# Routing work of a mixture-of-experts layer cut into other pieces between the output tiles

### What is the reference?

```python
def _L0_attn_ref(x, Wq, Wk, Wv, Wo, bo):        # 16 heads of 64, energy over heads only
    q = (x @ Wq).reshape(N, S, HEADS, HEAD_DIM)
    k = (x @ Wk).reshape(N, S, HEADS, HEAD_DIM)
    v = (x @ Wv).reshape(N, S, HEADS, HEAD_DIM)
    ...
    energy = jnp.einsum('nahd,nbhd->nab', q, k)
    attention = jax.nn.softmax(energy / np.sqrt(HEAD_DIM), axis=2)
    out = jnp.einsum('nab,nbsd->nasd', attention, v)
    out = out.reshape(N, S, HID)
    return out @ Wo + bo

def _L0_ffn_ref(x, gate_W, gate_b, expert_W, expert_b):
    B, S, D, E, K = (4, 2048, 1024, 8, 2)
    EPS, W_THRES, TEMP = (0.0001, 0.1, 1.0)
    scores = jnp.maximum((x @ gate_W + gate_b) / TEMP, EPS)
    p = jax.nn.softmax(scores, axis=-1)
    _, topk_idx = jax.lax.top_k(p, K)
    topk_mask = jax.nn.one_hot(topk_idx, E, dtype=p.dtype).sum(-2) > 0
    w = jnp.maximum(p, W_THRES)
    w_gather = jnp.take_along_axis(w, topk_idx, axis=-1)
    w = w / jax.lax.stop_gradient(w_gather.sum(-1, keepdims=True))
    comb = jnp.where(topk_mask, w, jnp.zeros_like(w))
    y = jnp.einsum('bsd,edf->bsef', x, expert_W) + expert_b
    return jnp.einsum('bsef,bse->bsf', y, comb) / K

mod = (_silu(c) @ wmod).reshape(16, 6, 1, -1)   # sa, ca, ga, sb, cb, gb; ga, gb clipped
x = x + ga * _L0_attn_ref(_layernorm(x) * (1 + ca) + sa, ...)
x = x + gb * _L0_ffn_ref(_layernorm(x) * (1 + cb) + sb, ...)
```

### What was edited?

VectorE's choice is split: `choose` ends with the mask of the two chosen experts, and the new `weigh` computes the weights. For the first sequence the choice moves from behind output tile 17 to behind 18, the weights follow behind 19, the placing behind 20, the one-hots behind 21 to 24 and the last step behind 26. TensorE takes the ranks at the head of iteration 20 and two tables at the end of each of iterations 22 to 25, so each pair of tables stands one iteration behind the VectorE tile with its one-hots, where it stood two behind. For the second sequence the same pieces move up: weights, placing and the first one-hots all stand behind the first combine. LEAD goes from 12 to 10, so that two of the first sequence's expert tiles move back into the mixed part of the order.

```diff
--- before.py
+++ after.py
@@ -28,7 +28,7 @@
 NJ = 2 * NT + NEXP - 1
 
 
-LEAD = 12
+LEAD = 10
 ORDER = ([(0, j) for j in range(LEAD)]
          + [o[1:] for o in sorted(
              [((2 * (j - LEAD) + 1) / (2 * (NJ - LEAD)), 0, j) for j in range(LEAD, NJ)]
@@ -744,6 +744,8 @@
             if 5 <= v < 13:
                 fold(1, v - 5)
         for a in range(NU + 3):
+            if a == 20:
+                ranks(0)
             if a < NU:
                 output(a)
             if 2 <= a < NT + 2:
@@ -752,11 +754,9 @@
                 turn2(a - 2)
             if 3 <= a:
                 gate(a - 3)
-            if a == 19:
-                ranks(0)
-            if 21 <= a < 25:
-                table(0, 2 * (a - 21))
-                table(0, 2 * (a - 21) + 1)
+            if 22 <= a < 26:
+                table(0, 2 * (a - 22))
+                table(0, 2 * (a - 22) + 1)
         ev = point(0)
         pieces = [piece(ev, w) for w in range(16)]
         turn3(0)
@@ -766,11 +766,11 @@
             ev2, nxt = expert(i, pieces)
             give_back(ev, pieces)
             ev, pieces = ev2, nxt
-            if i == 1:
+            if i == 0:
                 ranks(1)
-            elif 3 <= i < 7:
-                table(1, 2 * (i - 3))
-                table(1, 2 * (i - 3) + 1)
+            elif i < 5:
+                table(1, 2 * (i - 1))
+                table(1, 2 * (i - 1) + 1)
 
 
     def dve(v):
@@ -986,6 +986,11 @@
             v.wait_ge(v_rt, b + 9)
             v.tensor_scalar(r.M, r.K, 1.5, None, ALU.is_lt).then_inc(v_rt, 1)
 
+        def weigh(n):
+
+            b = RT * n
+            r = RTS[n]
+            v.wait_ge(v_rt, b + RT_M)
             v.wait_ge(s_gx, n + 1)
             v.reduce_sum(r.m, r.P, axis=AX.X).then_inc(v_rt, 1)
             v.wait_ge(v_rt, b + 11)
@@ -1154,25 +1159,28 @@
             gate_weights(n)
         for i in range(NU):
             out_tile(i)
-            if i == 17:
+            if i == 18:
                 choose(0)
-            if i == 18:
+            if i == 19:
+                weigh(0)
+            if i == 20:
                 place(0)
-            if 19 <= i < 23:
-                onehot(0, 2 * (i - 19))
-                onehot(0, 2 * (i - 19) + 1)
-            if i == 24:
+            if 21 <= i < 25:
+                onehot(0, 2 * (i - 21))
+                onehot(0, 2 * (i - 21) + 1)
+            if i == 26:
                 finish(0)
         out_factors(NU - 1)
         choose(1)
         for i in range(NI):
             combine(i)
-            if i == 1:
+            if i == 0:
+                weigh(1)
                 place(1)
-            elif 2 <= i < 6:
-                onehot(1, 2 * (i - 2))
-                onehot(1, 2 * (i - 2) + 1)
-            elif i == 6:
+            if i < 4:
+                onehot(1, 2 * i)
+                onehot(1, 2 * i + 1)
+            elif i == 4:
                 finish(1)
 
 
@@ -1302,7 +1310,7 @@
         for a in range(NU + 2):
             if 2 <= a < NT + 2:
                 values(1, a - 2)
-            if a == 18:
+            if a == 19:
                 gate_exps(0)
             if a < NU:
                 x1_std(a)
```

### What did one profiled run look like?

One profiled execution on the slowest core, in us unless ns is written; L12 is line 12 of the kernel. 1 busy time (PEld: TensorE's weight loads), 2 busy tenths in 40 slices (PEclk: granted clock), 3 DMA queues, 4 the chain that ended last, 5 costly groups with the idle time before them and its releaser, 6 DMA issues.

```text
span 1078.4 us, 16729 instructions; the slowest of 8 cores (1070.2 to 1078.4 us)
## 1 busy us (share of the span) xinstructions
PE 882.1 (82%) x5264; PEld 425.5 (39%) x5264; DVE 442.9 (41%) x763; ACT 470.9 (44%) x998; POOL 217.4 (20%) x182
## 2 busy tenths in 40 slices
PE   3636478899999998999476965998899999999992
PEld 0113244455544343444233423553344434443441
DVE  1468867921213623434565345642122222222221
ACT  3112133432345445565312235454565656655660
POOL 0100000000000000000000200333564446445642
PEclk9667699999999999999778886899999999999997
DMA  8899722366492399645994981555998889987986
GB/s 256 190 234 211 154 81 92 105 116 95 64 153 44 51 215 236 212 147 164 187 209 163 199 280 69 99 110 115 176 169 161 164 153 170 172 159 146 182 160 99
DMA packets 58697, 166.14 MB, mean 154 GB/s; under 512 B 7660, under 2 KB 7660, under 8 KB 58616
## 3 DMA queue, kind: packets, MB, share of 16 engines
q0 software_dynamic: 35536, 95.01, 52.5%
q1 hardware_dynamic: 23080, 70.06, 19.6%
HBM read 131.06 MB, written 67.64 MB: 184 GB/s over the span
## 4 chain that ended last, share of the span: by engine, by line
DMA 40%; PE 34%; issue 10%; DVE 8%; ACT 4%; SPq 2%; POOL 1%; DVEq 0%; POOLq 0%; ACTq 0%
DMA out<-ysb,idx 29%; PE psC L514 5%; DMA xo<-x 4%; PE psC L579 3%; PE psB L596 3%; PE psA L579 3%; PE psA L596 2%; DMA out<-xo 2%; PE psA L447 2%; DMA WM<-wmod 2%; PE psB L579 2%; DMA xb<-x 2%; DVE lnst L843 2%; SPq L1452 1%; PE psT L610 1%
## 5 line engine op out<-in xcount | busy, mean ns | idle before, releaser
L1357 POOL DMA_INDIRECT out<-ysb,idx x78 | 122.0, 1564 | 223.2 <-DMA out<-ysb,idx 131.3
L1322 ACT ACTIVATE hgT<-psC,shift,scale 128x128 bf16<-128x128 bf16 x312 | 113.3, 468 | 84.1 <-PE psC L672 84.1
L1322 ACT ACTIVATE hgT<-psT,shift,scale 128x128 bf16<-128x128 bf16 x312 | 113.2, 467 | 82.2 <-PE psT L672 78.1
L692 PE MATMUL psA<-EXP,hgT 128*128 x624 | 145.7, 388 | 4.0 <-issue 3.6
L692 PE MATMUL psB<-EXP,hgT 128*128 x624 | 144.4, 385 | 0.7 <-issue 0.2
L1122 DVE SCALAR_TENSOR_TENSOR ysb<-psB,wsl,gb 128x1024 f32<-128x1024 f32 x39 | 50.1, 1284 | 137.6 <-PE psB L697 126.1
L1122 DVE SCALAR_TENSOR_TENSOR ysb<-psA,wsl,gb 128x1024 f32<-128x1024 f32 x39 | 50.1, 1284 | 131.4 <-PE psA L697 118.2
L692 PEld LDWEIGHTS psA<-EXP,hgT 128*128 128x128 bf16 x624 | 60.8, 100 | 72.5 <-issue 10.6
L692 PEld LDWEIGHTS psB<-EXP,hgT 128*128 128x128 bf16 x624 | 60.5, 99 | 68.7 <-issue 6.6
L1343 POOL DMA_INDIRECT hg<-h2scr,idx x78 | 77.1, 988 | 21.0 <-issue 20.5
L610 PE MATMUL psT<-id,h2b 128*128 128x128 bf16 x256 | 21.9, 235 | 55.9 <-ACT h2T L1268 55.9
(11 more groups left out here) (228 smaller groups left out, 1292.9 us busy)
## 6 DMA issues: line engine op xcount, KB each, us to landing
xb<-x SPq DMA_DIRECT2D x32, 512.0 KB, 4.3
xo<-x SPq DMA_DIRECT2D x32, 512.0 KB, 5.7
EXP<-expw POOLq DMA_DIRECT2D x8, 2048.0 KB, 35.1
out<-xo SPq DMA_DIRECT2D x32, 512.0 KB, 6.4
WM<-wmod SPq DMA_DIRECT2D x16, 512.0 KB, 19.1
h2scr<-h2b SPq DMA_DIRECT2D x32, 256.0 KB, 5.9
WMB<-wmod POOLq DMA_DIRECT2D x2, 2048.0 KB, 30.4
WM<-wmod POOLq DMA_DIRECT2D x2, 2048.0 KB, 23.9
```

The costliest lines, as they stand in the source:

```text
L692: t.matmul(halves(y)[h], hgT[i % 3][:, k, :], pieces[w][0], start=(k == 0), stop=False)
L1322: m = s.activation(hgT[i % 3][:, k, :], psH[i % 2][:, 128 * k:128 * k + 128], AF.Identity, bias=shift[:, k, n:n + 1], scale=scale[:, k, n: ...
L1357: g.indirect_dma_start(dout[n], bass.IndirectOffsetOnAxis(idx[n][:, j:j + 1], 0), ysb[i % NYS], None, compute_op=ALU.add).then_inc(d_y[n], 16)
```

### How long did it take before?

| | |
|---|---|
| median of 3 runs | 1083.37 us (1080.21 to 1083.56) |
| profiled execution | 1080.03 us; span of the slowest core 1078.4 us |
| PE busy | 882.1 us, 82% of the span |
| DVE busy | 442.9 us, 41% |
| ACT busy | 470.9 us, 44% |
| POOL busy | 217.4 us, 20% |
| chain that ended last | DMA 40%, PE 34%, issue 10%, DVE 8% |

### What was predicted before the run?

Between 514 and 605 us VectorE and TensorE's order of waits were taken as the bound. From 1083.4 us, minus 16 us at the front (20 less 4 for transfers) and minus 1 us in the expert stage gave 1066 us, range 1056 to 1077 us.

### What happened to the run time?

The kernel now needs 1.6% less time.

The changed kernel takes 1064.32 us (median of 4 runs, 1063.67 to 1066.08) against 1083.37 us; the ratio is 0.984, with a 95% interval of 0.982 to 0.986. On another chip it took 1061.23 us, again at a ratio of 0.984 (0.980 to 0.988).

A forecast was written before the change was run, and what follows sets the result against it.

The forecast's parts named there:

- a front: Output tiles with the first sequence's routing: waits removed give 20 us, transfers take 4 us off, minus 16 us.
- an expert stage: From the last output tile's add to the end: later second scatter against two leading tiles fewer, net taken as minus 1 us.
- some 5 us at the ranks and 1 us for the weights: TensorE's waits for the first sequence's choice and weights, in place of 15.5 us of idling behind the choice.
- Behind the placing: TensorE's wait behind the first sequence's placing: some 4 to 5 us stay of 7.
- waits for tables: One-hots on VectorE: taking tables close behind them removes 14.7 us of waits, about 9 us of which were exposed.
- The split and place of the choice: First sequence's routing at the front: shorter TensorE waits behind choice and placing, 9 + 2 us in the sum.
- What is handed back behind tile 25: Front: tiles already wait 14.4 us for x and expert 7's load meets later tiles, so 4 us comes off.
- the second scatter leaves later: Expert stage: second sequence's early pieces stand before the second combine, so the second scatter leaves some 7 us later.
- two leading tiles fewer: Expert stage: LEAD = 10 takes about 10 us out of the chain of serial scatters.
- held by the serial scatters of the leading tiles: Expert stage: serial scatters were the hold anyway; TensorE's waits end with a queued gather, 3.61 us at the largest.
- The strongest way to end slower: Tiles 19 to 31 paced by x and expert weights, late second scatter adding 7 us: 1090 us; slower by over 0.3%, chance 0.06.

The follow-up runs named there:

- second run of the whole change: The whole change repeated on another chip, against the kernel before: 1061.23 us, ratio 0.984 (0.980 to 0.988).

### Why was the prediction right, and which terms were off?

The forecast was 1066 us, the kernel took 1064.32 us. Its reasons were a front (the output tiles with the first sequence's routing) that gives 20 us and hands 4 back to transfers, and an expert stage whose losses and gains nearly cancel.

**The main cause is the front: the first sequence's routing no longer stops the output tiles.** With that part alone, and the second sequence's routing and LEAD as before, the kernel ran at a ratio of 0.985 (0.977 to 0.992), the same as the whole change with 0.984 (0.982 to 0.986). From the add of output tile 17 to that of tile 31 it took 119.3 us against 134.4 us (mean of 8 cores).

**Which waits fell was forecast rightly.** VectorE's choice had begun after 6.08 us of waiting for the last gate matmul, and TensorE idled 15.48 us behind it; the forecast was some 5 us at the ranks and 1 us for the weights instead, and the trace shows 4.86 us and 1.63 us. Behind the placing it was 7.11 us, forecast 4 to 5 us, measured 4.29 us. Of VectorE's 14.7 us of waits for tables about 9 us were taken to be exposed; with the tables put back two iterations behind their one-hots, and all else of the front kept, the waits returned (15.1 us) and the stretch from tile 17 to 25 grew from 73.4 to 80.9 us, with 6.1 us of it left at the last add. So this term is 6 to 7.5 us and not 9. The split and place of the choice, forecast at 11 us, leave 9.0 us at the last add, across two chips. The stretch from 17 to 25 went from 93.8 us to 74.1 us (73.1 to 73.4 us in two other runs): 20 us, as summed.

**The 20 us are a net of two larger terms, of which the forecast had one.** In that stretch VectorE's waits for TensorE fell by 29.2 us, from 34.0 to 4.8 us (mean of 8 cores), and 9.9 us of waits for x came in, where there had been none. The forecast put all that transfers hand back at 4 us and behind this stretch. Its discount, 9 us for 14.7 us of table waits, stood in for them without naming them: with the table waits back, waits for x in the stretch were 1.7 us. The weights of three other experts are being loaded there; that these loads are the reason is likely and was not tested.

**What is handed back behind tile 25 was sized too small, and its cause is shown only in part.** Forecast 4 us, measured 6.1 us: the six tiles from 25 to 31 take 46.8 us where they took 40.7 us. Only 2.6 us of it are longer waits for x (16.5 against 13.9 us, mean of 8 cores). The forecast's reason was that expert 7's load, 2 MB which can be loaded only once the routing's tables are done, now meets later tiles. It does, from 4.6 us ahead of tile 25's add to 11.7 us behind it on one core. With that load left out the six tiles took 36.6 us against 47.5 us on the same chip, so it costs 10.9 us in the changed kernel; but it met output tiles in the kernel before as well, and what it cost there was not measured. So the front came out at -13.5 us, forecast -16 us. The Trainium skill, DMA: Bandwidth & Descriptors, section "Issuing engines are not separate DMA queues", says that transfers from different engines run on the same 16 DMA engines and interleave. The trace agrees: the load is issued by GpSimd, the loads of x by SyncE, and without the one, waits for the other fell from 17.6 to 8.8 us on one core.

**The expert stage nearly cancelled, and both terms had the right sign.** That the second scatter leaves later was priced at 7 us; measured 8.2 us (15.2 against 7.0 us behind the first), and 10.8 us by the 13th scatter. With the second sequence's early pieces but 12 leading tiles the kernel was no faster than before (ratio 0.998, 0.994 to 1.002), and the stage took 442.1 us against 430.4 us with the old places, so the early pieces cost 11.7 us. That two leading tiles fewer take about 10 us out was priced rightly: with the old places, LEAD = 10 brought the stage from 430.4 to 420.6 us, 9.8 us. With both, the stage takes 429.6 us: forecast -1 us, measured -0.8 us against the run with the first sequence's part alone. So with 10 leading tiles the early pieces cost 9.0 us. Against the kernel before it is -3.8 us; 3.0 us of these are also in the run whose expert stage is that of before (433.4 against 430.4 us). That run was on another chip, and this remainder has no cause shown.

**That the total fell within 2 us is partly luck.** The front gave 2.5 us less than forecast, and the expert stage 2.8 us more, 3.0 us of which have no cause shown. The early pieces cost 11.7 us at 12 leading tiles, where 7 us were priced.

**A reason that was incomplete.** The forecast said that this stage was held by the serial scatters of the leading tiles. The runs show why that delay is never absorbed: from the second sequence's first scatter to the last one it is 309 to 314 us in every kernel that was profiled, so what delays that one scatter, whether leading tiles, late routing pieces or a late table, moves the end by about as much. The forecast had this only for the two terms that it priced. Whether the serial scatters or TensorE, which idles only 10 to 16 us in that stretch, would hold it if the other were shorter is open.

**The strongest way to end slower did not come.** It had the output tiles paced by transfers, so that the front gives nothing, and the late scatter in full. The second half is true. The first is half true: tiles wait 29.1 us for x on one core after the change, 12.9 us before, but only on top of tiles that are much closer together.

### What carries over to other kernels?

Work that is woven between the tiles of a pipeline should be cut so that no piece stands between a result and the engine that waits for it for longer than that engine has other work, and a consumer should be placed where its input is just done and its buffer is needed next: here one iteration later cost 6 to 7.5 us. Before moving such work earlier, find the event that the end follows (here the first scatter of the longer serial chain), and put nothing ahead of it that it doesn't need; here the early routing of the second sequence gave away 9.0 of the 9.8 us that the shorter lead had won, and leaving it where it was would have been better by as much in the expert stage. When a stage gets faster, price the transfers that it will now meet.

### What was not expected of the hardware?

TensorE's idling had a second price here beyond the wait. On core 0 the pair of tables that follows TensorE's 9.97 us of idling takes 3.67 us, the next pair 2.01 us. The windows of core 0 after show the granted clock over each pair (columns: busy us and instructions of PE, PEld, DVE, ACT and POOL, then the clock, the DMA share and GB/s):

```profile
671.40:675.10 3.70, 3.65 (x18) 3.68 (x19) 3.49 (x9) 0.00 (x0) 0.13 (x1) 0.50 0.00 0
681.40:683.40 2.00, 2.00 (x19) 1.95 (x19) 1.59 (x3) 0.00 (x0) 0.00 (x0) 1.00 0.26 102
```

It is 0.50, the level of 1.2 GHz, over the first and 1.00, that of 2.4 GHz, over the second. The Trainium skill, TensorE: Matmul & The Clock Gate, section "What's actually happening", gives these as the only two levels, and this trace agrees for both pairs.

One load of 2 MB of weights, converted from f32 to bf16 on the way, cost 10.9 us in six tiles that each move 1.25 MB (512 KB of x, 512 KB and 256 KB of results). It landed 26.7 us after its issue (core 1, second run of the whole change), and x took 11.4 us to land between 580 and 625 us, where it took 5.8 us in the run without that load (medians of four and five transfers).
